# Sums and maxima over partitions on TensorE, half a projection in the bridge and the values in the token loop

**Trace summary.** The page is one execution under the profiler, slowest core; times in us unless marked ns, Lnnn a source line. Parts: engine busy times, 40 slices in busy tenths (PEclk is TensorE's granted clock), DMA queues, the critical chain, the costliest instruction groups (busy, mean ns, idle before and its releaser), DMA issues. The chain is left out here.

```text
span 1873.8 us, 27774 instructions
## 1 busy us (share of the span) xinstructions
PE 1671.6 (89%) x9298; PEld 1278.4 (68%) x9298; DVE 1238.5 (66%) x3492; ACT 841.6 (45%) x2015; POOL 327.2 (17%) x323
## 2 busy tenths in 40 slices
PE   5287884689799998899989999998999999989998
PEld 2175562467666665899976666665899999956564
DVE  6978765467466634378757667665788888855553
ACT  3755553355454443466644333223433333355443
POOL 4676560220100000044442000000000000010000
PEclk8588997699999998999999999998999999999999
DMA  3000000000588993000137537631000100021121
GB/s 110 1 13 1 1 1 17 1 30 1 132 157 154 158 150 89 6 1 2 49 119 152 135 74 144 109 88 41 24 2 1 24 1 2 1 91 40 41 40 40
DMA packets 58294, 104.91 MB, mean 56 GB/s; under 512 B 9375, under 2 KB 13447, under 8 KB 58152
## 3 DMA queue, kind: packets, MB, share of 16 engines
q1 hardware_dynamic: 57048, 101.89, 24.9%
q10 hardware_dynamic: 1104, 1.24, 0.3%
HBM read 100.68 MB, written 2.42 MB: 55 GB/s over the span
## 5 line engine op out<-in xcount | busy, mean ns | idle before, releaser
L767 PE MATMUL L_ffn_ps_acc<-L_ffn_hidden,L_ffn_down 128*128 128x512 f32 x640 | 325.8, 593 | 0.8 <-DVE L_ffn_hidden L904 0.4
L1292 ACT ACTIVATE L_xattn_prob<-L_xattn_ps_s,L_xattn_less 128x154 f32<-128x154 f32 (+1 forms) x384 | 195.0, 517 | 272.4 <-DVE L_xattn_less L1331 272.2
L1258 PE MATMUL L_xattn_ps_o<-L_xattn_values,L_xattn_probT 128*128 128x128 f32 (+1 forms) x1920 | 245.8, 275 | 0.5 <-DVE x_tokens L1379 0.5
L1258 PEld LDWEIGHTS L_xattn_ps_o<-L_xattn_values,L_xattn_probT 128*128 128x128 f32 (+1 forms) x1920 | 229.4, 192 | 0.8 <-issue 0.7
L1331 DVE TENSOR_REDUCE L_xattn_less<-L_xattn_ps_s 128x1 f32<-128x616 f32 (+1 forms) x192 | 153.3, 799 | 89.1 <-PE L_xattn_ps_s L263 86.5
L261 PE MATMUL L_ffn_ps_h<-L_ffn_x_high,L_ffn_up_high 128*128 128x512 f32 x224 | 152.8, 682 | 5.4 <-POOL L_ffn_up_low L695 5.4
L888 DVE TENSOR_TENSOR L_ffn_gated<-L_ffn_middle,L_ffn_ps_h 128x512 f32<-128x512 f32 x132 | 90.6, 686 | 96.1 <-PE L_ffn_ps_h L263 56.2
L904 DVE TENSOR_TENSOR L_ffn_hidden<-L_ffn_middle,L_ffn_share 128x512 f32<-128x512 f32 x128 | 88.9, 709 | 97.4 <-ACT L_ffn_middle L837 79.7
L261 PE MATMUL L_ffn_ps_h<-L_ffn_x_high_odd,L_ffn_up_high 128*128 128x512 f32 x224 | 152.3, 680 | 0.0
L830 ACT ACTIVATE L_ffn_middle<-L_ffn_ps_h 128x512 f32<-128x512 f32 x132 | 77.8, 598 | 164.7 <-PE L_ffn_ps_h L263 162.7
L767 PEld LDWEIGHTS L_ffn_ps_acc<-L_ffn_hidden,L_ffn_down 128*128 128x128 f32 x640 | 118.2, 189 | 32.0 <-issue 4.9
(11 more groups left out here) (539 smaller groups left out, 3617.1 us busy)
## 6 DMA issues: line engine op xcount, KB each, us to landing
L_ffn_share<-L_ffn_shares SPq DMA_DIRECT2D x64, 512.0 KB, 11.4
L_ffn_share_rest<-L_ffn_shares SPq DMA_DIRECT2D x64, 512.0 KB, 17.2
L_ffn_share<-L_ffn_shares SPq DMA_DIRECT2D x32, 256.0 KB, 3.7
L_ffn_up<-L_ffn_ups SPq DMA_DIRECT2D x14, 512.0 KB, 5.7
L_ffn_down<-L_ffn_downs SPq DMA_DIRECT2D x6, 512.0 KB, 10.6
L_ffn_down<-L_ffn_downs SPq DMA_DIRECT2D x8, 256.0 KB, 5.3
l_cos<-dft_cos SPq DMA_DIRECT2D x1, 1024.0 KB, 5.4
l_sin<-dft_sin SPq DMA_DIRECT2D x1, 1024.0 KB, 7.4
```

Of the source, the lines that this page charges most:

```text
L767: pe.matmul(ps_acc[:], down(c), hidden[:, n % HIDDEN, :], start=(c == 0), stop=(c == N - 1 and kind != "gelu")).then_inc(hid_used, 1)
L1258: mm = pe.matmul(ps_o[:, 0:DIM], probT[0:rows, n % 2, c, :], values[0:rows, base + c, :], start=(G == 1 or u == 0) and c == 0, stop=(G == ...
L1292: ins = nc.scalar.activation(out, scores, ACT.Exp, bias=less[:, n % 2, g:g + 1], accum_out=total[:, n % 2, g:g + 1])
```

**Old kernel.**

| what | us |
|---|---|
| median of 3 runs | 1873.73 (1873.43 to 1874.42) |
| time of the profiled execution | 1875.76 |
| span of the profiled execution | 1873.8 |
| TensorE busy in the span | 1671.6 (89%) |
| VectorE busy | 1238.5 (66%) |
| ScalarE busy | 841.6 (45%) |
| GpSimd busy | 327.2 (17%) |

**Reference program.**

```python
# layer 0 feed-forward; xn = layernorm(layernorm(x))
beta = mean(abs(weight))                                  # 128x128, one number
w_q = clip(round(weight / (beta + EPS)), -1, 1)
gamma = max(abs(xn))                                      # over all 2048x128, one number
y = clip(xn * QB / gamma, -QB + EPS, QB - EPS) @ w_q * (gamma * beta / QB)
x = x + tanh(g_ffn[0]) * y
# layer 1 attention; keys are 154 context rows and the 512 rows of the sequence itself
xn, ln = layernorm(ctx), layernorm(layernorm(x))
q = ln @ Wq.T
k, v = split(concatenate([xn @ Wkv.T, ln @ Wlkv.T], axis=1))
attn = softmax(mask(rmsnorm(q) * SCALE @ rmsnorm(k).T))   # 2 heads of 64
x = x + tanh(g_xattn[1]) * ((attn @ v) @ Wo.T + bo)
```

**Patch.** Both reductions over partitions move to TensorE: the sum is a product with a matrix of ones, the maximum is a transpose, a reduction of one row on VectorE and a product with a row of ones. In the bridge only block 0 is projected, to queries and keys alone (256 columns), in two halves; its heads are scaled on VectorE. The keys and queries of block 1 and the values of blocks 0 and 1 are projected at the start of the token loop, into banks that are free there. VectorE takes over the copies of blocks 1 and 3 from PSUM, and ScalarE and VectorE run through their work in another order.

```diff
 # TensorE, bridge
+                pe.wait_ge(rows_done, 1)
+                pe.matmul(ps[:, 2, 0:1], ones[:], w_row[:], start=True, stop=True).then_inc(summed, 1)
-                for b in range(BLOCKS):
+                for b in (0, 1, 3, 2):
                     pe.wait_ge(normed_pool if b % 2 else normed_act, b // 2 + 1)
+                    if b == 2:
+                        pe.wait_ge(beta_done, 1)
                     turn(b)
+                pe.wait_ge(rows_done, 2)
+                pe.transpose(ps[0:1, 6, 0:PART], x_row[:], m.ident[:]).then_inc(x_turned, 1)
+                pe.wait_ge(x_found, 1)
+                pe.matmul(ps[:, 7, 0:1], ones[0:1, :], x_one[:], start=True, stop=True).then_inc(x_spread, 1)
...
                 quantised(0)
-                quantised(1)
                 context_keys(0)
+                quantised(1)
...
-                project(0)
+                for j in range(J):
+                    mm = pe.matmul(ps[:, 4 + j, 0:2 * DIM], m.xt[:, j * PART:(j + 1) * PART], w_lat[:, 0:2 * DIM], start=True, stop=True)
+                    if j % 2:
+                        mm.then_inc(p_ready, 1)
...
-                project(1)
 # ScalarE, bridge
...
                 normalise(0, 4)
-                context_keys(1)
-                keep(0, BLOCKS + 1, "ln_l_g", "ln_l_b")
+                context_keys(0)
+                keep(0, 5, "ln_l_g", "ln_l_b")
                 deviation(slice(J, 2 * J), 5, 1)
                 normalise(1, 5)
+                context_keys(1)
                 context_values(0)
+                deviation(slice(2 * J, 3 * J), 6, 1)
+                keep(1, 6, "ln_l_g", "ln_l_b")
                 context_values(1)
-                deviation(slice(2 * J, 3 * J), 6, 1)
                 root_mean_square(0, R)
                 context_values(2)
                 context_values(3)
-                keep(1, BLOCKS + 2, "ln_l_g", "ln_l_b")
                 deviation(slice(3 * J, 4 * J), 7, 1)
                 squared(0)
-                values_of(0)
+                squared(1)
                 root_mean_square(1, PART)
-                squared(1)
-                values_of(1)
 # VectorE, bridge
...
+                heads = qk[:, 0].rearrange("p j (g d) -> p (j g) d", d=L1_DH)
+                dve.tensor_tensor(heads, heads, inv[:, 1, :].unsqueeze(2).to_broadcast([PART, 4 * J, L1_DH]), ALU.mult).then_inc(qk_scaled, 1)
 # GpSimd, bridge
-                pool.partition_all_reduce(w_sum[:], w_row[:], PART, bass.bass_isa.ReduceOp.add).then_inc(all_done, 1)
...
-                pool.partition_all_reduce(x_max[:], x_row[:], PART, bass.bass_isa.ReduceOp.max).then_inc(all_done, 1)
 # TensorE, token loop
                 scores(0)
+                half = lambda bank, j: bank[:, j % 2 * 2 * DIM:(j % 2 + 1) * 2 * DIM]
+                for j in range(J):
+                    project(1, j, half(ps_a[:, j // 2, :], j), slice(0, 2 * DIM))
+                for j in range(J):
+                    project(0, j, half((ps_b, ps_o)[j // 2], j), slice(2 * DIM, 4 * DIM))
...
+                    if i == 1:
+                        copies_done(i - 1)
+                        for j in range(J):
+                            project(1, j, ps_a[:, j // 2, j % 2 * 2 * DIM:(j % 2 + 1) * 2 * DIM], slice(2 * DIM, 4 * DIM))
 # VectorE, token loop
                 maxima(0)
+                dve.wait_ge(p_ready, J)
+                dve.tensor_copy(qk[:, 1, :, :], ps_a[:].rearrange("p b (j n) -> p (b j) n", j=2)).then_inc(qk_kept, 1)
+                dve.wait_ge(squares, 1)
                 over_rms(1)
```

More of the change, by code:

```diff
@@ L1457, in latent_bridge @@
         tw, wq = sb("tw", [DIM, DIM]), sb("wq", [DIM, DIM])
-        w_row, w_sum, beta, w_inv, factor = (sb(n, [PART, 1]) for n in ("w_row", "w_sum", "beta", "w_inv", "factor"))
-        x_rows, x_row, x_max, limit, floor = sb("x_rows", [PART, BLOCKS]), *(sb(n, [PART, 1]) for n in ("x_row", "x_max", "limit", "floor"))
+        w_row, beta, w_inv, factor = (sb(n, [PART, 1]) for n in ("w_row", "beta", "w_inv", "factor"))
+        x_rows, x_row, limit, floor = sb("x_rows", [PART, BLOCKS]), *(sb(n, [PART, 1]) for n in ("x_row", "limit", "floor"))
+        ones, x_one = sb("ones", [PART, PART]), sb("x_one", [1, 1])
         rows, w = sb("rows", [R, N, CDIM]), sb("w", [CDIM, 3 * DIM])
@@ L1468, in latent_bridge @@
         names = ("w_in", "rows_in", "fold_in", "lw_in", "steps", "shifts_ready", "moments_done", "sd_done", "rstd_done", "normed_act", "normed_pool",
-                 "turned", "kept", "rows_done", "all_done", "w_ready", "x_ready", "y_ready", "folded", "fold_kept", "c_normed", "c_turned",
+                 "turned", "kept", "kept_dve", "rows_done", "summed", "beta_done", "x_turned", "x_found", "x_spread", "w_ready", "x_ready", "y_ready", "folded", "fold_kept", "c_normed", "c_turned",
                  "c_turned_kept", "k_ready", "cv_ready", "squares", "ksq_kept", "cv_kept", "ss_done", "rms_done", "inv_ready", "scaled", "k_turned",
-                 "ck_kept", "p_ready", "qk_kept", "v_kept", "qk_turned", "kept_late", "q_kept", "pool_steps")
+                 "ck_kept", "p_ready", "qk_kept", "qk_scaled", "qk_turned", "heads_kept", "pool_steps")
         (w_in, rows_in, fold_in, lw_in, steps, shifts_ready, moments_done, sd_done, rstd_done, normed_act, normed_pool,
-         turned, kept, rows_done, all_done, w_ready, x_ready, y_ready, folded, fold_kept, c_normed, c_turned,
+         turned, kept, kept_dve, rows_done, summed, beta_done, x_turned, x_found, x_spread, w_ready, x_ready, y_ready, folded, fold_kept, c_normed, c_turned,
          c_turned_kept, k_ready, cv_ready, squares, ksq_kept, cv_kept, ss_done, rms_done, inv_ready, scaled, k_turned,
-         ck_kept, p_ready, qk_kept, v_kept, qk_turned, kept_late, q_kept, pool_steps) = (sem(n) for n in names)
+         ck_kept, p_ready, qk_kept, qk_scaled, qk_turned, heads_kept, pool_steps) = (sem(n) for n in names)
         head = lambda h: slice(h * L1_DH, (h + 1) * L1_DH)
@@ L1516, in context_values @@
                     mm.then_inc(cv_ready, 1)
[L1518 to L1521, removed]
+                pe.wait_ge(shifts_ready, 1)
+                pe.wait_ge(rows_done, 1)
+                pe.matmul(ps[:, 2, 0:1], ones[:], w_row[:], start=True, stop=True).then_inc(summed, 1)
                 pe.wait_ge(fold_in, 48)
@@ L1527, in _ @@
                     mm.then_inc(folded, 1)
-                for b in range(BLOCKS):
+                for b in (0, 1, 3, 2):
                     pe.wait_ge(normed_pool if b % 2 else normed_act, b // 2 + 1)
+                    if b == 2:
+                        pe.wait_ge(beta_done, 1)
                     turn(b)
+                pe.wait_ge(fold_kept, 2)
+                pe.wait_ge(rows_done, 2)
+                pe.transpose(ps[0:1, 6, 0:PART], x_row[:], m.ident[:]).then_inc(x_turned, 1)
+                pe.wait_ge(x_found, 1)
+                pe.matmul(ps[:, 7, 0:1], ones[0:1, :], x_one[:], start=True, stop=True).then_inc(x_spread, 1)
                 pe.wait_ge(c_normed, 1)
-                pe.wait_ge(fold_kept, 2)
                 for i in range(N):
@@ L1553, in _ @@
                 turn(1)
-                pe.wait_ge(kept, BLOCKS + 1)
+                pe.wait_ge(kept, 3)
                 pe.wait_ge(cv_kept, 4)
-                project(0)
+                for j in range(J):
+                    mm = pe.matmul(ps[:, 4 + j, 0:2 * DIM], m.xt[:, j * PART:(j + 1) * PART], w_lat[:, 0:2 * DIM], start=True, stop=True)
+                    if j % 2:
+                        mm.then_inc(p_ready, 1)
                 pe.wait_ge(normed_pool, 3)
@@ L1559, in _ @@
                 pe.wait_ge(scaled, 1)
-                pe.wait_ge(kept, BLOCKS + 2)
+                pe.wait_ge(kept, 4)
                 for i in range(N):
@@ L1564, in _ @@
                         mm.then_inc(k_turned, 1)
-                pe.wait_ge(qk_kept, 1)
-                pe.wait_ge(v_kept, 1)
-                project(1)
+                pe.wait_ge(qk_scaled, 1)
+                for n in range(2):
+                    for j in range(J):
+                        mm = pe.transpose(ps[:, 4 + n, j * PART:(j + 1) * PART], qk[:, 0, j, wide(n)], m.ident[:])
+                    mm.then_inc(qk_turned, 1)
                 pe.wait_ge(normed_pool, 4)
                 turn(3)
[L1570 to L1575, removed]
             @block.scalar
@@ L1607, in root_mean_square, with squared @@
                     nc.scalar.activation(rms[0:rows_in_use, n, :], ss[0:rows_in_use, n, :], ACT.Sqrt, scale=1.0 / L1_DH).then_inc(rms_done, 1)
[L1609 to L1615, removed]
+                def squared(half):
+                    act.wait_ge(qk_kept, half + 1)
+                    at = slice(2 * half, 2 * half + 2)
+                    nc.scalar.activation(sq[:, 0, at, :], qk[:, 0, at, :], ACT.Square).then_inc(squares, 1)
                 act.wait_ge(shifts_ready, 1)
                 deviation(slice(0, HALF), 1, 0)
[L1619 to L1622, removed]
```

(118 more changed lines are left out.)

3 lines of the change are left out of this document (removed).

**Predicted.** In the bridge no engine was taken as full; a chain over four engines sets its end. The terms -11.7 + 6.7 - 10 + 5 = -10 us gave 1864 us, range 1858 to 1869.5.

**After the run.** Run time stayed within half a per cent, down by 0.21%.

| | us |
|---|---|
| before, median of 20 runs | 1874.39 (1869.30 to 1880.22) |
| after, median of 20 runs | 1871.07 (1865.81 to 1873.71) |
| ratio after to before | 0.9979 (95% interval 0.9970 to 0.9988) |
| time of the profiled execution after | 1869.36 |

The kernel is faster by about 3.9 us (1874.39 x 0.0021; 2.2 to 5.6 by the interval), where 10 were forecast. The measured time lies above the stated range.

The account below looks back on a forecast made before the run.

Parts of the forecast that it names:

- GpSimd's idle gaps belong to the reductions; without them the limit comes 11 to 12 us earlier.: Bridge up to the clip: GpSimd's gaps of 7.28, 6.88 and 5.84 us come from the reductions; -11.7 us in the sum.
- ScalarE's new order delays the projection by about 6 us.: Bridge, limit to block 0's projection: ScalarE reads the context keys' second half only after normalising block 1; +6.7 in the sum.
- From the projection's start to the bridge's end 10 us fewer, 11 where the trace has 21.: Bridge's end: half of the first projection stays, near 3.3 us, the second leaves; -10 us in the sum.
- The token loop gives back 5 us: 3 on VectorE, 2 for the values of block 1.: Token loop's start: VectorE's copy and wait for squares cost about 3 us, block 1's values near 2; +5 in the sum.

**Why the prediction missed.**

**The main cause of the outcome.** The two reductions over partitions on TensorE, with the new order of the work up to the clip, gain 11.6 us (with these alone, and everything behind the clip as before, the ratio was 0.9938, interval 0.9919 to 0.9957). The other half of the change, which puts ScalarE's work behind the clip in a new order and moves projections from the bridge into the token loop, loses 5.2 us when it is tried alone (1.0028, 1.0016 to 1.0041). Added up, the halves would gain 6.4 us; together they gained 3.9 (0.9979). The 2.5 us between are within what the intervals of the three ratios leave open together. One trace of the second half shows a place where they may be real: the token loop, with the same instructions, took 122.44 us with the second half alone, its first scores at a granted clock of 1.00, and 124.46 and 125.46 with both, its first scores at 0.50.

The mean lengths of the four stretches, from three traces of the kernel before and two of the changed one, set against the four terms of the forecast (us):

| stretch | before | after | change | forecast |
|---|---|---|---|---|
| bridge's start to the limit | 27.85 | 16.82 | -11.0 | -11.7 |
| limit to first projection | 16.34 | 21.85 | +5.5 | +6.7 |
| first projection to token loop | 19.73 | 11.89 | -7.8 | -10 |
| token loop | 117.07 | 124.96 | +7.9 | +5 |
| sum | | | -5.5 | -10 |

- *GpSimd's idle gaps belong to the reductions; without them the limit comes 11 to 12 us earlier.* Right; it came 11.0 us earlier. GpSimd began on block 1 0.1 us after its statistics, where before it began 9.7 us after them (315.68 to 325.40), and the path from the last row maximum to the limit fell from 6.3 to 1.8 us. What the new order of the work up to the clip is worth by itself was not tried. The Trainium skill, "VectorE: DVE Perf Modes", section "Why `tensor_reduce` can't reduce along partition axis", sends reductions over partitions to GpSimd; for 128 single values the measurement decides otherwise here, with 1.8 us by TensorE and VectorE against 6.3.
- *ScalarE's new order delays the projection by about 6 us.* Right, and shown; it was 5.5 where the sum had 6.7. TensorE stood 4.17 us at the copy of the context keys, ScalarE 3.97 us at the turned block 1. With the old order alone put back, this stretch fell to 15.40 us and the ratio from 0.9979 to 0.9958.
- *From the projection's start to the bridge's end 10 us fewer, 11 where the trace has 21.* The 11 was close (12.36 and 11.41). The 21 was wrong as a basis. I took the two projections at a granted clock of 0.56 to 0.60 as what the kernel before pays in every run. Of the five traces that keep both projections, two had the stretch in 21.4 and 21.7 us at a granted clock of 0.70, and three in 18.8 to 18.9 us at 0.83. The term is 7.8 instead of 10. The clock differed on one chip too: the bridge's first stretch took 28.11 us at 0.50 and 27.26 at 0.56 in two traces of the kernel before. The Trainium skill, "TensorE: Matmul & The Clock Gate", section "What's actually happening", says that the point at which the clock changes varies from run to run; these two traces agree.
- *The token loop gives back 5 us: 3 on VectorE, 2 for the values of block 1.* This is the step that failed most: it gave back 7.9. Both causes named are real, and neither was counted too low. What had no term in the sum is TensorE's lower clock (granted 0.50, 1.2 GHz).

  In the trace with the reductions left on GpSimd, where the first scores ran at a granted clock of 1.00, the chain of block 1 on VectorE put off the third scores by 2.2 us (13.0 us after the stage's start instead of 10.8). With the chain moved out of the way, the values cost 1.8 us between the third scores and the first weighted sum (3.15 us instead of 1.33, at 1.00). That makes 4.0 of the 5. But with the whole change the first weighted sum came 7.2 and 8.2 us later than before, and the other 3 to 4 us, an estimate from these differences, are work at the lower clock. The first scores ran at 0.50 and took 2.59 us instead of 1.39, and everything behind them moved. Then TensorE stood 4.38 us ahead of the third scores, behind VectorE's chain, where it stood 1.56 before; they ran at 0.50 too (2.59 us instead of 1.39), and the projection of the values behind them took 2.29 and 3.76 us instead of 1.99.

  With the chain put behind the first tile's work, and GpSimd's bias additions moved ahead of its scaling so that they hold nothing up, the wait ahead of the third scores was 1.54 us, they ran at 1.00, the loop fell to 120.41 us and the ratio to 0.9955, with the same projections on TensorE. With VectorE's move alone the loop did not gain (125.79 us): the wait had gone to GpSimd.

The direction held; two sizes failed, 2.2 and 2.9 us of a sum of 10, and the other two, 0.7 less gained and 1.2 less lost, nearly cancel. The sum of the stretches, -5.5, lies within the interval of the measured -3.9 (2.2 to 5.6), and outside them the traces differ by 0.4 us in the mean. Whether the last 1.5 us are more than the spread of two and three traces stays open.

**What to carry to other kernels.**

A change of several parts is worth timing in parts: here one half gained 11.6 us and the other gave back most of it. The parts need not add up: the same token loop took 122.4 to 126.0 us in four traces here, by the clock at its start and behind its waits. Work that was moved out of one stage into the start of the next was paid for here by the first chain that waited for it, on every engine of that chain; a move on one engine alone handed the wait to the next. A duration of TensorE read from one trace holds for that trace's clock; where the stretch has pauses, a second trace tells whether the term is stable. And a wait of TensorE can cost more than its length: here the third scores took 2.59 us behind a wait of 4.4 us, and 1.39 behind one of 1.5. The last wait alone does not tell the clock, as the loop's first scores took 1.39 us behind 2.84 us before the change and 2.59 behind 1.17 after it.

**What the runs showed of the hardware.**

VectorE's small operations on the ternary weights slowed down when GpSimd's work moved into their time. Before, with GpSimd idle in the trace, two passes over 128x128 took 0.23 us each:

```profile
321.36 0.23 DVE L1720 TENSOR_SCALAR latb_wq<-latb_wq 128x128 f32<-128x128 f32 x1
321.62 0.23 DVE L1721 TENSOR_SCALAR latb_wq<-latb_wq 128x128 f32<-128x128 f32 x1
```

After, the same two took 0.95 and 1.40 us and ended at 321.46 and 322.89, each 0.09 us after a pass of GpSimd (321.37 and 322.80):

```profile
320.31 1.06 POOL L1788 TENSOR_TENSOR x_norm<-x_norm,latb_rstd 128x512 f32<-128x512 f32 x1
320.51 0.95 DVE L1728 TENSOR_SCALAR latb_wq<-latb_wq 128x128 f32<-128x128 f32 x1
321.33 1.47 POOL L1799 TENSOR_TENSOR latb_rows<-latb_rows,latb_cmoments 77x768 f32<-77x768 f32 x1
...
321.49 1.40 DVE L1729 TENSOR_SCALAR latb_wq<-latb_wq 128x128 f32<-128x128 f32 x1
```

This cost VectorE 1.9 us ahead of the limit; how much of it reached the limit was not tried. The Trainium skill, "SBUF — State Buffer", section "Who interferes with whom", says that `tensor_scalar` on VectorE can need the port pair that it shares with GpSimd, and that the one that comes second waits for the other's whole instruction; the ends in this trace agree.
